# Fused graph network and attention kernel: distance terms to VectorE, and a new order of work at the end of graph 1

### Which function is being tuned?

```python
# per graph: x is 512 x 128, adj is 512 x 512 of 0 and 1; bn is a batch norm folded to scale and shift
xc = x.T
h = relu(bn1(conv1d(xc, 1 tap)))
x_conv = relu(bn2(conv1d(h, 17 taps)) + xc).T
s = x @ w_se.T + b_se                          # 3 numbers for each node
A = exp(-(sq[:, None] + sq[None, :] - 2 s @ s.T)) * adj      # sq = sum(s * s)
x_nmp = A @ relu(x @ w_msg.T + b_msg)
r, z = sigmoid(gates of [x_conv, x_nmp] and x)
n = tanh(gi_n + r * gh_n)
x1 = layernorm(x + (1 - z) * n + z * x)
zz = x1 @ W.T + bW
e = leaky_relu(ai[:, None] + aj[None, :])      # ai, aj: two columns of zz
att = softmax(where(adj > 0, e, masked), with one sink column)
out = layernorm(x1 + att @ zz)
```

### Which lines change?

GpSimd's `distance_columns` keeps the squares alone (`distance_squares`); the copy of s, its low part and both doublings go to VectorE (`distance_terms`). `uv_turn(0)` moves behind the last shared products of graph 0, and the second pair of message blocks of graph 1 moves forward on TensorE and VectorE. For graph 1 the r and z products go ahead of the n products; the x product of part 2 goes from GpSimd (with its ScalarE helper `z_plus_three`) to VectorE; `p_turn(0, 3)` goes first of the four. The leaky pass of the first two chunks is done in two halves, the first of them on the columns of part 1 (`aj_ahead`, `leaky_ahead`). The tile x1 is gone: `seed` takes y's transpose from its bank, less its mean, times rstd * den, which GpSimd makes for each chunk (`fold_den_row`). Removed without a place below are `x1_out` on ScalarE and VectorE, `seed_last`, `z_plus_three` and the calls of `norm_shift` for graph 1.

```diff
-        P_BANK = [(B_C, B_D, B_IN, B_C)] * (G - 1) + [(B_C, B_A, B_R, B_Z)]
+        P_BANK = [(B_C, B_D, B_IN, B_Z)] * (G - 1) + [(B_C, B_A, B_R, B_C)]
         LAST_HALF = B_A
+        AJ_AHEAD = B_D
...
-            bank, at = ((B_B, D + 2), (B_D, 3 * D), (B_IN, 3 * D), (B_C, 3 * D))[c]
+            bank, at = ((B_B, D + 2), (B_D, D), (B_IN, 3 * D), (B_Z, 3 * D))[c]
...
-            def distance_columns(g):
...
+            def distance_squares(g):
                 sv = msg_raw[:, :, D:D + SE]
...
                 uq = uv[:, :, 4 * SE:4 * SE + 1]
-                pool.wait_ge(uv_ready, 2)
                 pool.wait_ge(s["msg_raw_done"], 2 * (g + 1))
                 if g:
                     pool.wait_ge(s["uv_mm"], g)
-                pool.tensor_copy(u_view(0).bitcast(F32R), twice(sv)).then_inc(s["uv_sh"], 1)
                 pool.tensor_tensor(s_sq[:], sv, sv, ALU.mult).then_inc(s["uv_squares"], 1)
-                pool.wait_ge(s["uv_sh"], g + 1)
-                pool.tensor_tensor(u_view(1).bitcast(F32R), twice(sv), u_view(0),
-                                   ALU.subtract).then_inc(s["uv_sl"], 1)
                 pool.wait_ge(s["uv_squares"], g + 1)
                 pool.tensor_tensor(sq_a[:], s_sq[:, :, 0:1], s_sq[:, :, 1:2],
                                    ALU.add).then_inc(s["uv_sum1"], 1)
-                pool.wait_ge(s["uv_sl"], g + 1)
-                pool.tensor_scalar(v_view(0), u_view(0), 2.0, None, ALU.mult)
-                pool.tensor_scalar(v_view(1), u_view(1), 2.0, None, ALU.mult)
                 pool.wait_ge(s["uv_sum1"], g + 1)
                 pool.tensor_tensor(sq_b[:], sq_a[:], s_sq[:, :, 2:3], ALU.add).then_inc(s["uv_sum"], 1)
                 pool.wait_ge(s["uv_sum"], g + 1)
                 pool.wait_ge(s["uv_sql"], g + 1)
                 pool.tensor_scalar(uv[:, :, VOFF + 4 * SE + 2:VOFF + KU],
                                    uv[:, :, 4 * SE:4 * SE + 2], -1.0, None,
-                                   ALU.mult).then_inc(s["uv_done"], 1)
+                                   ALU.mult).then_inc(s["uv_squares_done"], 1)
...
-            def x_times(k):
-                g, at = PARTS[k][0], nodes(k)
-                pool.wait_ge(s["tz3_done"], 1)
-                pool.wait_ge(s["y_done"], parts_to[g - 1])
-                pool.tensor_tensor(x_part[:, at], tz3[:, at], xT[:, g, at], ALU.mult).then_inc(s["x_part_done"], 1)
...
                 pool.tensor_tensor(scale_den[:], rstd[:], den[:, 0, :], ALU.mult).then_inc(s["x1_folded"], 1)
                 pool.tensor_tensor(shift_den[:], shift1[:], den[:, 0, :], ALU.mult).then_inc(s["x1_folded"], 1)
+            def fold_den_row(c):
+                pool.wait_ge(s["p_done"], C * (G - 1) + c + 1)
+                if c == 0:
+                    pool.wait_ge(s["x1_seeded0"], C)
+                pool.tensor_tensor(scale_den[:, c:c + 1], rstd[:, c:c + 1], den[:, G - 1, c:c + 1],
+                                   ALU.mult).then_inc(s["den_folded"], 1)
...
-            distance_columns(0)
+            distance_squares(0)
...
-            distance_columns(1)
+            distance_squares(1)
...
-            x_times(2)
             norm_scale(1)
             norm_scale(2)
+            fold_den_row(0)
+            fold_den_row(1)
+            fold_den_row(2)
...
-                    act.wait_ge(s["pT_mm"], i - C + 1)
+                    act.wait_ge(s["pT_mm"], C if c < C - 1 else 1)
...
-                act.wait_ge(s["pT_mm"], i + 1)
+                act.wait_ge(s["pT_mm"], i + 1 if g else (c + 1) % C + 1)
...
+            def leaky_ahead(c):
+                act.wait_ge(s["aj_ahead_mm"], 1)
+                act.wait_ge(s["z_att_done"], parts_of[G - 1][0] + 1)
+                act.activation(leaked[:, c, 0:HALF], AJ_AHEAD[:, 0:HALF], ACT.Prelu, bias=z_att[:, c, AI:AI + 1],
+                               scale=1.0, alpha=ALPHA)
+            def leaky_rest(c):
+                act.wait_ge(s["aj_mm"], parts_to[G - 1])
+                act.activation(leaked[:, c, HALF:N], AJ_BANK[G - 1][:, HALF:N], ACT.Prelu, bias=z_att[:, c, AI:AI + 1],
+                               scale=1.0, alpha=ALPHA).then_inc(s["leaky_done"], 1)
...
             n_gate(1)
-            z_plus_three(2)
             n_gate(2)
+            p_out(0, 3)
             p_out(0, 0)
             p_out(0, 1)
             p_out(0, 2)
-            p_out(0, 3)
-            x1_out(1)
-            leaky(1, 0)
-            leaky(1, 1)
+            leaky_ahead(0)
+            leaky_ahead(1)
+            leaky_rest(0)
+            leaky_rest(1)
             leaky(1, 2)
             exp_scores(1, 0)
+            exp_scores(1, 1)
             leaky(1, 3)
-            exp_scores(1, 1)
             exp_scores(1, 2)
             exp_scores(1, 3)
             p_out(1, 2)
-            seed_last()
             p_out_half(1, 3)
...
+            def distance_terms(g):
...
+                sv = msg_raw[:, :, D:D + SE]
+                dve.wait_ge(s["msg_raw_done"], 2 * (g + 1))
+                dve.wait_ge(uv_ready, 2)
+                if g:
+                    dve.wait_ge(s["uv_mm"], g)
+                dve.tensor_copy(u_view(0).bitcast(F32R), twice(sv)).then_inc(s["uv_sh"], 1)
+                dve.wait_ge(s["uv_sh"], g + 1)
+                dve.tensor_tensor(u_view(1).bitcast(F32R), twice(sv), u_view(0), ALU.subtract).then_inc(s["uv_sl"], 1)
+                dve.tensor_scalar(v_view(0), u_view(0), 2.0, None, ALU.mult)
+                dve.wait_ge(s["uv_sl"], g + 1)
+                dve.tensor_scalar(v_view(1), u_view(1), 2.0, None, ALU.mult).then_inc(s["uv_terms_done"], 1)
...
             def seed(c):
                 g = G - 1
-                dve.wait_ge(s["p_done"], C * g + c + 1)
+                k = parts_of[g][c // 2]
+                dve.wait_ge(s["den_folded"], c + 1)
                 if c == 0:
                     dve.wait_ge(s["z_mm"], len(PARTS))
                 if c == 1:
-                    dve.wait_ge(s["pT_done1"], g)
+                    dve.wait_ge(s["leaky_done"], C * g + 2)
                 if c == 2:
                     dve.wait_ge(s["leaky_done"], C * (g + 1))
-                for k in parts_of[g]:
-                    dve.wait_ge(s[f"x1_done{k}"], 1)
-                dve.tensor_scalar(out_chunk(g, c), x1[:, c, :], den[:, g, c:c + 1], None,
-                                  ALU.mult).then_inc(s["x1_seeded1"], 1)
+                dve.wait_ge(s["mv_done"], k + 1)
+                dve.tensor_scalar(out_chunk(g, c), chunk(Y_BANK[k], c), mv[:, c, 0:1], scale_den[:, c:c + 1],
+                                  ALU.subtract, ALU.mult).then_inc(s["x1_seeded1"], 1)
...
+            distance_terms(0)
...
             mask_AT(0, 2)
+            messages(1, 1)
             mask_AT(0, 3)
+            distance_terms(1)
             shift_x(1)
             edge_mask(0, 3)
             edge_mask(0, 2)
             conv_sum_up(0)
-            messages(1, 1)
...
             n_hidden(1)
             x_times(1)
+            n_hidden(2)
             n_sum(1)
-            n_hidden(2)
+            x_times(2)
...
-            x1_out(2)
...
+            seed(3)
...
-                pe.wait_ge(s["uv_done"], g + 1)
+                pe.wait_ge(s["uv_squares_done"], g + 1)
+                pe.wait_ge(s["uv_terms_done"], g + 1)
...
+            def aj_ahead():
+                k = parts_of[G - 1][0]
+                pe.wait_ge(s["z_att_done"], k + 1)
+                pe.wait_ge(s["pT_done1"], G - 1)
+                for c in chunks(k):
+                    last = pe.transpose(chunk(AJ_AHEAD, c), z_att[:, c, AJ:AJ + 1].to_broadcast([P, P]), ident[:])
+                last.then_inc(s["aj_ahead_mm"], 1)
...
-                for k in parts_of[g]:
-                    if g and P_BANK[g][c].name == Y_BANK[k].name:
-                        pe.wait_ge(s[f"x1_done{k}"], 1)
+                if g and c == 2:
+                    pe.wait_ge(s["x1_seeded1"], 2)
+                if g and c == 3:
+                    pe.wait_ge(s["pT_done0"], g + 1)
                 pe.wait_ge(s[f"z_done{g}"], len(parts_of[g]))
-                if not g and c == 0:
+                if not g and c in (0, 3):
                     pe.wait_ge(s["x1_seeded0"], C)
                 if not g and c == 3:
-                    pe.wait_ge(s["pT_done0"], 1)
+                    pe.wait_ge(s["tz_done"], len(PARTS))
                 if g and c == 0:
-                    pe.wait_ge(s["pT_done3"], g)
+                    pe.wait_ge(s["pT_done0"], g)
...
-                    if part == 3:
-                        uv_turn(0)
...
             conv2_shared_plain(0)
+            uv_turn(0)
             conv1(1)
...
+            message(1, 1)
             distances(0, 3)
             conv2_odd(0, 2, ODD)
-            message(1, 1)
...
-            n_sum(1)
-            n_sum(2)
             conv_rz(1)
             conv_rz(2)
+            n_sum(1)
             conv_n(1)
+            n_sum(2)
             conv_n(2)
+            p_turn(0, 3)
```

(47 more changed lines are left out.)

### What did one profiled run look like?

The page is one execution under the profiler, slowest core; times in us unless marked ns, Lnnn a source line. Parts: engine busy times, 40 slices in busy tenths (PEclk is TensorE's granted clock), DMA queues, the critical chain, the costliest instruction groups (busy, mean ns, idle before and its releaser), DMA issues. The chain is left out here.

```text
span 78.3 us, 1426 instructions; the slowest of 8 cores (75.9 to 78.3 us)
## 1 busy us (share of the span) xinstructions
PE 67.1 (86%) x422; PEld 54.4 (69%) x422; DVE 53.6 (68%) x155; ACT 44.0 (56%) x86; POOL 29.9 (38%) x63
## 2 busy tenths in 40 slices
PE   3999993799999999299999999999994999499500
PEld 1346681679995485288999963899993999299400
DVE  5200789139999999607998589525079999898860
ACT  0625590498175292088552048698299279976610
POOL 5075499839915099870000700001004240004830
PEclk9999999999999999999999999999999999999995
DMA  0969999999996000000000000000000000000035
GB/s 6 243 125 302 307 328 280 234 298 391 317 283 257 22 0 4 0 4 0 4 0 8 0 0 0 0 0 0 0 0 0 8 0 0 4 0 0 0 112 156
DMA packets 4633, 7.24 MB, mean 92 GB/s; under 512 B 401, under 2 KB 1810, under 8 KB 4626
## 3 DMA queue, kind: packets, MB, share of 16 engines
q1 hardware_dynamic: 3952, 6.88, 29.3%
q10 hardware_dynamic: 674, 0.27, 1.3%
HBM read 6.63 MB, written 0.52 MB: 91 GB/s over the span
## 5 line engine op out<-in xcount | busy, mean ns | idle before, releaser
L1194 PE MATMUL bank<-hh,wh 128*128 128x256 f32 x41 | 12.1, 294 | 0.0
L1196 PE MATMUL bank<-hh,wl 128*128 128x256 f32 x41 | 11.6, 282 | 0.0
L1195 PE MATMUL bank<-hl,wh 128*128 128x256 f32 x41 | 11.5, 282 | 0.0
L1399 PE MATMUL bank<-z,attention_space 128*128 128x128 f32 x64 | 8.1, 275 | 0.0
L1195 PEld LDWEIGHTS bank<-hl,wh 128*128 128x128 f32 x41 | 7.7, 189 | 0.5 <-issue 0.2
L1194 PEld LDWEIGHTS bank<-hh,wh 128*128 128x128 f32 x41 | 7.8, 189 | 0.3 <-issue 0.2
L1196 PEld LDWEIGHTS bank<-hh,wl 128*128 128x128 f32 x41 | 7.7, 188 | 0.0
L1399 PEld LDWEIGHTS bank<-z,attention_space 128*128 128x128 f32 x64 | 7.6, 192 | 0.0
L528 ACT ACTIVATE E<-bank 128x512 f32<-128x512 f32 x8 | 4.7, 596 | 4.5 <-PE bank L1241 2.4
L1327 PE MATMUL bank<-AT,msg 128*128 128x512 f32 x16 | 7.2, 592 | 0.0
L380 POOL TENSOR_TENSOR rstd<-var_eps,half_power 128x2 f32<-128x2 f32 (+1 forms) x3 | 2.9, 952 | 10.6 <-DVE var_eps L897 10.5
(11 more groups left out here) (157 smaller groups left out, 177.1 us busy)
## 6 DMA issues: line engine op xcount, KB each, us to landing
adjT<-adjT_dram SPq DMA_DIRECT2D x2, 1024.0 KB, 13.0
adj_in<-adj_dram SPq DMA_DIRECT2D x2, 1024.0 KB, 14.7
attention_space<-weights_dram SPq DMA_DIRECT2D x1, 576.0 KB, 7.6
xT<-xT_dram SPq DMA_DIRECT2D x2, 256.0 KB, 5.5
attention_space<-weights_dram SPq DMA_DIRECT2D x2, 256.0 KB, 6.4
gate_w<-weights_dram SPq DMA_DIRECT2D x1, 384.0 KB, 9.4
out_dram<-out_sb ACTq DMA_DIRECT2D x1, 256.0 KB, 2.4
out_dram<-out_sb SPq DMA_DIRECT2D x2, 128.0 KB, 2.3
```

The source lines that it names most:

```text
L1194: pe.matmul(out, w[0], r[0], start=start, stop=False)
L1195: pe.matmul(out, w[0], r[1], start=False, stop=False)
L1196: return pe.matmul(out, w[1], r[0], start=False, stop=stop)
L1399: last = pe.matmul(out_chunk(g, c), pT[:, c, m * P:(m + 1) * P], z[:, g, m, :], start=False, stop=m == C - 1, skip_group_check=True)
```

### What were the times without the change?

| what | before |
|---|---|
| time, median of 3 runs | 80.11 us (79.88 to 80.8) |
| the profiled execution's own time | 80.11 us |
| its span (slowest of 8 cores; 75.9 to 78.3) | 78.3 us |
| TensorE busy | 67.1 us (86%) |
| VectorE busy | 53.6 us (68%) |
| ScalarE busy | 44.0 us (56%) |
| GpSimd busy | 29.9 us (38%) |

### Faster or slower?

The edit saved 3.6% of the run time.

| | before | changed |
|---|---|---|
| time, median of 12 runs each | 80.68 us (79.58 to 81.87) | 77.05 us (76.82 to 77.35) |
| ratio | 1 | 0.964, 95% interval 0.961 to 0.968 |
| span of the profiled execution, slowest core | 78.3 us | 75.0 us |
| spans of its 8 cores | 75.9 to 78.3 us | 74.1 to 75.0 us |

The ratio leaves out the runs of the kernel before that lay over 1.5% above its fastest, or in which one die was longer than the other at a lower clock, and so lies nearer to 1 than the quotient of the two medians. Note the last row of the table: before, the cores lie 2.4 us apart, and after the change 0.9 us. The time is that of the slowest core.

The account below looks back on a forecast made before the run. The prediction took TensorE to set the pace: 3.0 us at the front (about 1.6 and 1.4 us of two waits) plus 0.9 us at the tail, 3.9 us off 80.11 us, gave 76.2 us, range 75.1 to 78.2 us.

Parts of the forecast that it names:

- The first wait, graph 0's: TensorE's 1.72 us idle before graph 0's uv turn: about 1.6 us should go, with GpSimd done near 11 us.
- The second wait, graph 1's: TensorE's 1.55 us idle before graph 1's uv turn: about 1.4 us should go, the second half of message rows also coming earlier.
- The front as a whole: Both TensorE waits before the uv turns together: 3.0 us off, carried along by a busy TensorE.
- VectorE would find room for the extra operations: At graph 1, VectorE pays some 0.8 us, expected to fit since its queue moves forward as well.
- The tail: 0.9 us for gates and y: At the end, 0.9 us off together from n products behind r and z and a shorter y difference.
- nothing for the leaky pass and the order of p: Earlier leaky pass and freed p order add nothing: VectorE still has graph 0's output statistics before its last half copy.
- The sum, 76.2 us: Whole kernel: 3.0 us at the front plus 0.9 us for gates and y, 3.9 us off 80.11 us.

### Why was the prediction right in its sum and wrong in one of its terms?

The change has a front and a tail. The front gives four of GpSimd's ten distance operations to VectorE, moves graph 0's uv turn (TensorE's transpose of the distance columns) to a later place and graph 1's second pair of message blocks to an earlier one. The tail is the new order of work from graph 1's gates on.

The main cause of the gain lies in the front: TensorE no longer waits for GpSimd's distance columns of graph 1. Those columns took 5.0 us on most cores and up to 6.6 us on some; TensorE, busy till then, waited 1.2 us on the good cores and up to 2.87 us on the worst, and around the end of the longest of these waits its granted clock fell to 0.50 for some three microseconds. The slowest of eight cores sets the time, so the median paid for the worst core. With the front of the change alone the kernel took 78.16 us beside 81.73 for the one before on the same chip. Moving the message pair to its earlier place alone gave 78.46 us, and giving four operations to VectorE alone 78.33 us, both beside 81.95: either is enough to have the columns done before TensorE comes. In 27 of the 29 executions of kernels with either of the two whose spans are on record, the eight cores lay within 1.8 us of each other; without them they lay 2.0 us or more apart in 39 of 41.

How much the front is worth depends on the lagging cores. In the only one of the 17 runs of the kernel before, beside the front alone, in which no core lagged, it took 79.32 us; from there the front takes some 1.2 us off, about as much as the tail takes off every core (1.1 us). And not every lag is this wait: in other executions one core's granted clock was at 0.50 as early as 7.2 us, one core's first load landed late, and one run of the front alone, 81.07 us, has a slow core that no trace explains.

- *The first wait, graph 0's: "about 1.6 us of the first wait to go."* This step failed. The wait of 1.72 us was read on the slowest core's page and taken for all; seven of the eight cores of that same execution did not have it, and the longest of them was only 1.1 us shorter (77.2 us beside 78.3). GpSimd was done with graph 0 at 9.9 to 11.6 us after the change, near the 11 us that were estimated. But on those seven cores the turned columns came no earlier for it: ScalarE began V, its copy of them, at 12.56 to 13.94 us before, and at 13.99 to 14.84 us on all eight after, as the turn itself had been moved behind other products. With VectorE's weight split held back until GpSimd was done, no core waited for graph 0 and the time stayed at 81.77 us beside 81.73.
- *The second wait, graph 1's: "about 1.4 us of the 1.55 us."* The mechanism was right and the term was too small. All cores had it; the worst had twice as much, and lost again by the clock. From the start of graph 0's conv sum (VectorE's sum behind the convolution) to its first gate, with the tail changed alone, six cores took 8.35 us and two took 10.83 and 11.29 us; with the front alone all took 6.6 to 6.8 us.
- *The front as a whole: 3.0 us.* Measured 3.6 us (81.73 to 78.16) by the medians, with the two terms off in opposite ways, so that it is luck in part that 3.0 came so near. A core that does not lag gains less: the best run of the kernel before on that chip was 79.32 us, the best with the front alone 78.06.
- *VectorE would find room for the extra operations: 0.8 us.* Right. The four took 0.18 us each for graph 1, and ahead of the second uv turn TensorE stood idle for 0.05 us on one core and not at all on the others.
- *The tail: 0.9 us for gates and y, nothing for the leaky pass and the order of p.* Right in kind. From the start of graph 1's conv sum to the end of the last output the kernel before took 23.26 us and the changed one 22.14 us, so 1.1 us; 0.7 us of it is the order of the products, as putting the n products back ahead showed (22.84 us). The remaining 0.4 us were not taken apart. VectorE has hardly a gap behind the third chunk's scores, and the chain that ended last is VectorE's alone, as the prediction had it. Made alone, the tail showed next to nothing in the time, 81.4 us beside 81.73, though all eight cores took 1.1 us less from conv sum to last output; more cores lagged in those runs than in the kernel before (34 of 80 in place of 36 of 136, by over some 1.2 us), and why is open.
- *The sum, 76.2 us, measured 77.05.* 3.9 us were to come off 80.11; 3.6 came off by the medians, and 2.9 by the ratio of 0.964. In the profiled executions the last output rows came 4.0 us earlier on the slowest core (75.70 to 71.67 us), but what follows them, the stores, took 3.4 us in place of 2.6. Over all cores that stretch is 2.6 to 3.3 us before and 2.5 to 3.4 us after, so whether the change itself lengthened it is open; it was not tried.

The Trainium skill, "SBUF — State Buffer", section "Who interferes with whom", says that a VectorE instruction with two SBUF inputs, or in a two-port mode, competes with a GpSimd instruction that reads SBUF for a shared pair of ports, and that the one that issues first holds it for its whole instruction while the other is fully blocked. The trace of the tail alone agrees that small GpSimd copies are held and come out just behind VectorE's operations: on one core at 25.95 us behind a subtraction with two SBUF inputs that ended at 25.88, on another at 28.51 us behind 28.44. One instruction's length did not bound the hold, though: on the second of these cores the copy stayed behind four groups of VectorE work in a row, 2.42 us. Why the same copy took 0.81 us on six cores and 2.42 us on two of that execution, with the same start 0.2 us behind VectorE's, was not settled.

### What carries over to other kernels?

Read a wait on all cores before it is priced: a page shows the slowest core, and a wait that stands on one core of eight is worth little if the next core is slow for another reason (here 1.72 us on one core, with the next core only 1.1 us shorter). A chain of small GpSimd operations beside a busy VectorE had no fixed length here (5.0 to 6.6 us for the same ten), so it needs slack ahead of its reader; starting it earlier and shortening it were substitutes, not sums (78.46 and 78.33 us alone, 78.16 us together). An improvement at the end of a kernel is best read on that stage of every core: here it was 1.1 us on each, and the median of the time, set by lagging cores, showed 0.3 us.

### What was not expected of the hardware?

- A GpSimd operation on 24 columns took 0.2, 0.8 or 2.4 us by what VectorE ran beside it, and the cores of one execution differed in it.
- Around the end of a long wait TensorE's granted clock fell to 0.50 and stayed there for some three microseconds: 0.85 and 0.65 us after the products had begun again on two cores (waits of 2.83 and 2.81 us), and 0.5 us before that on a third (2.87 us). After waits of 1.2 to 1.86 us on other cores it stayed at 1.00.
